# The late pair of maxima chunks between the scores of the two slots

### What is the reference?

```
q, k, v = heads(xn @ Wq), heads(xn @ Wk), heads(xn @ Wv)
att = jnp.einsum('bhid,bhjd->bhij', q, k) / DIM_HEAD ** 0.5
att = att + alibi_bias(S, N_HEADS)[None]
p = jax.nn.softmax(att, axis=-1)
out = jnp.einsum('bhij,bhjd->bhid', p, v)
...
return out @ Wo
```

### What does the change do?

In TensorE's loop over the steps the late pair of maxima chunks is issued after the scores of the first slot instead of after those of the second. The order of chunks and items among themselves, their banks, and the programs of the other engines stay as they are.

```diff
                 if early_pair(K) is not None:
                     maxima(early_pair(K))
                 scores(s)
-                scores(s + 1)
                 if late_pair(K) is not None:
                     maxima(late_pair(K))
+                scores(s + 1)
                 if side_item(K):
                     item(side_item(K))
                 if K:
```

### Where does the old version spend its time?

The page is one execution under the profiler, slowest core; times in us unless marked ns, Lnnn a source line. Parts: engine busy times, 40 slices in busy tenths (PEclk is TensorE's granted clock), DMA queues, the critical chain, the costliest instruction groups (busy, mean ns, idle before and its releaser), DMA issues.

```text
span 1548.1 us, 30578 instructions
## 1 busy us (share of the span) xinstructions
PE 1388.1 (90%) x11916; PEld 591.3 (38%) x11916; DVE 1158.4 (75%) x3027; ACT 734.7 (47%) x982; POOL 978.0 (63%) x445
## 2 busy tenths in 40 slices
PE   4688445799999999999999999999999999999956
PEld 3577342233333333333333333333333333333324
DVE  6433567787888888888888888888888888888535
ACT  4433132355455555545554555555545555554513
POOL 2011200077887787778877877787778877878850
PEclk9799575699999999999999999999999999999978
DMA  3000100000000000000000000000000000000000
GB/s 102 1 2 2 54 0 1 1 1 8 8 8 17 9 8 8 18 11 12 11 14 8 9 17 8 8 8 17 8 8 8 17 9 9 8 8 8 16 16 28
DMA packets 37679, 20.07 MB, mean 13 GB/s; under 512 B 27552, under 2 KB 32544, under 8 KB 37408
## 3 DMA queue, kind: packets, MB, share of 16 engines
q1 hardware_dynamic: 37536, 18.11, 4.5%
HBM read 16.79 MB, written 1.18 MB: 12 GB/s over the span
## 4 chain that ended last, share of the span: by engine, by line
PE 70%; DVE 10%; ACT 3%; POOL 3%; issue 3%; POOLq 0%; DVEq 0%
PE ps L704 24%; PE ps L593 8%; PE ps L686 6%; PE ps L680 6%; PE ps L683 6%; PE ps L663 5%; POOL accP L1278 3%; DVE junk L1111 2%; PE ps L609 2%; PE ps L631 2%; PE ps L638 2%; PE ps L618 2%; DVE arena L1159 2%; PE ps L692 2%; ACT big L899 1%
## 5 line engine op out<-in xcount | busy, mean ns | idle before, releaser
L1278 POOL TENSOR_TENSOR accP<-accP,big 128x1024 f32<-128x1024 f32 x320 | 754.7, 2358 | 96.3 <-ACT big L899 60.1
L1111 DVE CUSTOM_DVE_ANT_0 junk<-ps,dist 128x512 f16<-128x512 f32 x1024 | 664.6, 687 | 172.6 <-PE ps L593 172.3
L899 ACT ACTIVATE big<-ps 128x1024 f32<-128x1024 f32 x512 | 496.5, 1021 | 531.2 <-PE ps L686 386.5
L706 PE MATMUL ps<-big,arena 128*64 128x512 f32 x1024 | 485.2, 597 | 0.0
L704 PE MATMUL ps<-big,arena 128*64 128x512 f32 x1024 | 485.1, 596 | 0.0
L1159 DVE TENSOR_REDUCE arena<-big 128x64 f32<-128x256 f32 x512 | 277.9, 596 | 9.2 <-POOL accP L1267 9.2
L1274 POOL TENSOR_TENSOR accP<-big 128x1024 f32<-128x1024 f32 x32 | 75.5, 2360 | 258.9 <-ACT big L899 258.9
L593 PE MATMUL ps<-arena 64*128 64x512 f16 x1024 | 202.2, 390 | 24.0 <-DVE mx L1111 22.4
L704 PEld LDWEIGHTS ps<-big,arena 128*64 128x64 f32 x1024 | 130.6, 137 | 214.3 <-issue 157.0
L680 PE MATMUL ps<-arena 64*128 64x512 f16 x1024 | 195.2, 378 | 0.0
L683 PE MATMUL ps<-arena 64*128 64x512 f16 x1024 | 195.1, 377 | 0.0
(11 more groups left out here) (168 smaller groups left out, 1402.8 us busy)
## 6 DMA issues: line engine op xcount, KB each, us to landing
rec_b<-rec_row SPq DMA_DIRECT2D x62, 128.0 KB, 2.9
BK<-in_bk SPq DMA_DIRECT2D x32, 52.0 KB
big<-in_w SPq DMA_DIRECT2D x1, 1536.0 KB, 6.3
diag<-in_diag SPq DMA_DIRECT2D x8, 128.0 KB
out<-x SPq DMA_DIRECT2D x4, 256.0 KB, 2.3
dist<-in_dist SPq DMA_DIRECT2D x1, 992.0 KB, 4.9
den_c<-den_sb SPq DMA_DIRECT2D x62, 2.0 KB, 2.0
rec_row<-rec_c SPq DMA_DIRECT2D x62, 2.0 KB, 1.5
```

The source lines that it names most:

```text
L706: nc.tensor.matmul(PV[64:128, :], V1[:, a, J, 64:128], PS[:, place(s), 1, :], start=J == 0, stop=J == NT - 1).then_inc(pv_done, 1)
L899: nc.scalar.activation(PS[:, place(s), :, :], ps[:, b:b + 2, :], ACT.Exp).then_inc(exp_done, 1)
L1111: nc.vector.tensor_tensor_reduce(out=junk[:, g % MXB, :], in0=ps[:, 5 + g % MXB, :], in1=dist[:, c0:c0 + 512], scale=1.0, scalar=-3.0e38, ...
L1278: nc.gpsimd.tensor_tensor(accP[:, u % 2, :, :], accP[:, u % 2, :, :], PS[:, place(s), :, :], ALU.add).then_inc(sum_pool, 1)
```

### What were the times without the change?

| | us |
|---|---|
| median of 3 runs | 1549.82 |
| lowest and highest | 1547.22, 1559.78 |
| the profiled execution | 1549.92 |
| its span in the trace | 1548.1 |
| TensorE matmul busy (PE) | 1388.1 (90%) |
| VectorE busy (DVE) | 1158.4 (75%) |
| GpSimd busy (POOL) | 978.0 (63%) |
| ScalarE busy (ACT) | 734.7 (47%) |

### What was predicted before the run?

TensorE sets the pace, stopped by its step order at VectorE's release of a maxima bank. About 0.3 us a step, taken as 0.25 over 246 steps, adds 61 us; predicted 1608 us, range 1575 to 1638.

### Did it help?

Run time went up by 5.6%.

The changed kernel took 1641.03 us (median of 4 runs, 1631.21 to 1642.99), the kernel before 1549.23 us (4 runs, 1547.22 to 1559.78). The ratio is 1.0565, with a 95% interval from 1.0501 to 1.063: 92 us slower. About 8 of these go with the granted clock and not with the change. Three of the four runs of the changed kernel had a mean granted clock of 0.933 to 0.935 and took 1639 to 1643 us, the fourth had 0.944 and took 1631.2 us. Among the 13 runs of the kernel before that stand beside the experiments, those at 0.944 took 1547.3 and 1547.6 us, those at 0.932 to 0.934 took 1556.2 to 1559.8 us. At an equal clock the change costs about 84 us.

What follows compares the result with a forecast made beforehand.

Steps and rivals of the forecast that it cites:

- The forecast start of the late pair: On TensorE in an ordinary step: wanted at 789.33, the late pair goes at 789.73 after VectorE's bank release, waiting 0.40 us.
- the prediction's own prices: Loss per step: +0.31 us ordinary with item, +0.35 us VectorE behind, +0.40 us or more without item, +0.1 us diagonal.
- An ordinary step with an item: On TensorE, the item starts at 790.60 instead of 790.29, +0.31 us, as its own bank wait is now covered.
- VectorE gets its late chunks sooner: Late chunks reach VectorE 0.2 us sooner, giving some back where its work decides; about 0.3 us a step becomes 0.25.
- Diagonal steps: In 2 of 8 steps the first slot's longer scores hide most of the wait, leaving an estimated +0.1 us.
- Steps in which VectorE is behind: The late pair stays at 805.77, its scores end at 806.64, and the item moves from 806.29 to 806.64: +0.35 us.
- The 54 steps without an item: Steps without an item, counted as 8 of 32, have no second wait to win back: +0.40 us or more.
- The way to the other side: Steps with VectorE late are the bound; earlier late chunks and covered item wait gain 0.1 us a step: 1525 us; 0.05.

### Why was the prediction right in its mechanism and short in its size?

**The main cause, as forecast and shown.** The prediction said that the late pair would have to wait for VectorE's read of the early pair's first chunk, because three banks serve four chunks a step, and that the second slot's scores had covered this wait. So it was: the changed kernel is slower because its late pair is issued without the 0.65 us of scores that stood in front of this wait. TensorE now stands for 0.40 us between the first slot's scores and the late pair in every ordinary step (neither on the diagonal nor with VectorE behind). With the late pair put behind two of the second slot's three matmul pairs the wait was gone and the kernel took 1551.7 us against 1551.9 us for the kernel before, and behind one of them 1581.2 us. The split of the second slot's scores by itself costs nothing that these times can show. The forecast start of the late pair, 0.40 us after the first slot's scores, came true to 0.01 us.

**The size was too small: 61 us forecast, 92 us measured, 3 us above the range.** At an equal granted clock it was 84 us, and the loop of the two profiled executions lost 83. The counts of the trace times the prediction's own prices make 69 us, or 0.28 us a step; it took this as 0.3 and then took off 0.05, which left 61. Four terms were off.

- *An ordinary step with an item: +0.31 us forecast, +0.38 us measured on average, +0.41 us with a projection.* The prediction took the 0.09 us between late pair and item for a second bank wait, which the second slot's scores would cover. In the kernel before, the same 0.08 to 0.09 us stand ahead of the values in a step without an item, where no bank is asked for (829.23 + 0.22 = 829.45, the values start at 829.53). In the changed kernel, where the item's bank has long been free, the items still start 0.32 to 0.33 us behind the last scores. It is a gap in front of matmuls of another tile shape, and no reordering of waits covers it. Only with the other items (a row of maxima, a denominator, the output) was there about 0.05 us of wait to win back, and those steps lost 0.32 to 0.37 us. Over 109 steps the missing 0.07 us is 7 us.
- *VectorE gets its late chunks sooner, which gives 0.05 us a step back.* Almost nothing came back. In 13 of the 23 steps in which VectorE is behind its first chunk started 0.06 us sooner, less than 1 us in all. Elsewhere VectorE only took the chunks earlier and then waited longer for the next step, 203.5 us in all instead of 172.6. Over 246 steps 0.05 us is 12 us, the largest mistake: an engine with slack returns nothing for early work.
- *Diagonal steps: +0.1 us forecast, +0.19 us measured.* Their first slot has 0.87 us of scores instead of 0.65, so 0.18 of the 0.40 us of wait is left, a number that the trace before could have given. Over 60 steps 5 us.
- *Steps in which VectorE is behind: +0.35 us forecast, +0.42 us measured on average, up to +0.60.* The longest went from 5.59 to 6.18 us. Besides the gap of 0.1 us in front of the item, which the forecast left out, VectorE started its first chunk 851.0 - 849.1 = 1.9 us into that step instead of 804.9 - 803.2 = 1.7 us. Ahead of it stood VectorE's part of the item of the step before, a projection, whose ScalarE part comes behind the second exponential. Idle time of VectorE before that part (L1137), for ScalarE (L862), went from 27.5 to 47.5 us in all. With the late pair put behind two of the second slot's three matmul pairs, where ordinary steps lost nothing, VectorE's first chunk came as late in these longest steps (1.87 to 1.89 us), they took 0.17 to 0.18 us more than before, and all 23 together lost 1.2 us. So the delay comes with the split scores and not with the new wait of the ordinary steps, and it is worth about 1 us. That the later second exponential hands it on is argued from the order of the programs and not shown.

The 54 steps without an item lost 0.41 us each, as forecast. And 9 us of the profiled difference are none of the change's: they lie ahead of the loop, where from 60 to 130 us the granted clock was 0.70 in one execution and 0.96 in the other. Without them the time would have ended near 1632 us, inside the range.

**The way to the other side** said that the steps in which VectorE is late are the real bound and gain from earlier chunks. They are 23 of 246, and lost 0.42 us each on average instead of gaining.

The Trainium skill, "Perfetto Trace Analysis", section "Optimization Strategy", reads a gap that repeats on the engine that should be saturated as a possible lack of SBUF or PSUM buffers. By that rule the trace agrees: the repeating 0.40 us gap ends with the release of one of three PSUM banks. No run here gave the chunks a fourth bank.

### What carries over to other kernels?

Where an engine takes its work in the order of the program, as TensorE took its matmuls here, the place of an instruction decides how much work covers its wait: before you move it ahead, find what it waits for, and count the work that stands between the two. Cover beyond the wait is worth nothing (0.43 us did as well as 0.65 us here), and in steps without an item each bit below it cost in full: 0.22 us of cover against a wait of 0.40 us made the step 0.19 us longer, no cover 0.41 us. An earlier start for an engine that has slack should be put into the sum as zero.

### What did the runs show of the hardware?

A change of matmul tile shape on TensorE cost about 0.10 us here, at the granted clock of 1.00 that the loop had: matmul pairs of 64 rows follow each other after 0.22 us, whichever product they belong to, but after 0.32 us where the next has 32 rows, and the step without an item shows 0.32 us from scores (64*128) to values (128*64) as well. One more such change in each of 246 steps made the kernel before 18 us slower (1551.9 to 1570.2 us; 246 x 0.10 would be 25). Diagonal steps and steps without an item lost the full 0.10 us, and those in which VectorE is behind nothing. The Trainium skill, "TensorEngine Tiling (Array Packing)", section "Key Properties", says that changing the tiling mode drains the TensorE; these gaps agree with it.

The profile's own names for a wait can hide it: of the late pair's 0.40 us it puts 0.23 to VectorE's release, and the idle time before the weight load of the same pair mostly to "issue", 217.0 us in all. The distance between starts showed the wait.
